# A two-layer sequence block on eight cores: earlier first constants, another order of the first loads, hT awaited channel by channel, one page in another place

### What does this kernel compute?

```python
# attention-like half, on layernorm(x); T = 2048, D = 1024, DM = 256, DF = 4096
h = rmsnorm(x, norm1_w)
local = causal_depthwise_conv(h, conv_w)              # 7 taps
decay = clip(sigmoid(h @ Wdecay + bdecay), 0.05, 0.95)
updates = sigmoid(h @ Wgate + bgate) * h
state = cumsum(updates / max(cumprod_shifted(decay), 1e-7)) * cumprod(decay) * state_scale
mem = ((h @ Wk) @ M.T) @ Wmem * mem_scale
mixed = x + concat([local, state, mem]) @ Wc + bc     # Wc is 3D x D
ff = silu(rmsnorm(mixed) @ Wg) * (rmsnorm(mixed) @ Wup) @ Wdown
x1 = x0 + layernorm(mixed + ff)
# second half, on layernorm(x1): 8 experts, top 2 by sigmoid score, H = 512, and one shared expert
expert_out = sum over the top 2 of gate * (gelu(x @ W1[e] + b1[e]) @ W2[e] + b2[e])
y = x1 + layernorm(expert_out + gelu(x @ Ws1 + bs1) @ Ws2 + bs2)
```

### What does the change do?

- The three constants n1w, bd_c and bg_c are loaded ahead of x on SyncE's queue and counted on the semaphore of the first two; ScalarE's first hT waits for these five and no longer for all 14 later constants. The later ones are awaited by the first scaled_state.
- TensorE no longer waits for all 8 chunks of hT at the head of a block. Each matmul waits for its own chunk (for two at least), and turn_x fills the banks in the order 0, 1, 2, 3 in place of 2, 3, 0, 1.
- The second block of x is loaded once Wc2V has landed, and no longer once Wc3V has.
- Wc1V and Wc2V have a semaphore each, and block 0 mixes the first ten terms of tiles 0 and 1 (locT and kT) before it waits for Wc2V.
- In every other block the first parts of mix are as before; the split of the last tile, where turn_x of the next block is put in, is after term 12 in place of 9.
- The first h2Tin of the second stage is loaded ahead of the first five chunks of the ring, on the same queue.
- Page 4 of W1 and page 12 of W2 change places in SBUF: page 4 is loaded at the end of the feed-forward part, page 12 where page 4 was, later. Of the casts of pages, five in place of four stand in block 6 and three in place of four in block 7.

```diff
--- before.py
+++ after.py
@@ -46,7 +46,8 @@
-MIX = [(0, 0, 16), (1, 0, 10), (0, 16, 18), (1, 10, 18), (2, 0, 18), (3, 0, 9), (3, 9, 18)]
+MIX = [(0, 0, 16), (1, 0, 10), (0, 16, 18), (1, 10, 18), (2, 0, 18), (3, 0, 12), (3, 12, 18)]
+MIX_FIRST = [(0, 0, 10), (1, 0, 10), (0, 10, 18)] + MIX[3:]
@@ -254,9 +255,9 @@
         page_at = [at_p + 8 * KB * i for i in range(4)]
-        page_at += [top + 40 * KB, top + 48 * KB]
+        page_at += [at_g + 24 * KB, top + 48 * KB]
         page_at += [top + 8 * KB * i for i in (2, 3, 4, 0, 1)]
-        page_at += [at_g + 16 * KB, at_g + 24 * KB] + [at_z + 8 * KB * i for i in range(3)]
+        page_at += [at_g + 16 * KB, top + 40 * KB] + [at_z + 8 * KB * i for i in range(3)]
         page = [Region(nc, a).take(f"page{i}", [P, E * H], BF16) for i, a in enumerate(page_at)]
@@ -280,7 +281,7 @@
         x1L = [Region(nc, at_c + 4 * KB * i).take(f"x1L_{i}", [P, D]) for i in range(5)]
-        xsP = Region(nc, page_at[4]).take("xsP", [P, DC, FT], BF16)
+        xsP = Region(nc, page_at[12]).take("xsP", [P, DC, FT], BF16)
@@ -332,7 +333,7 @@
         wz_in = [sem(f"wz_in{i}") for i in range(2)]
-        wk_in = sem("wk_in"); wmem_in = sem("wmem_in"); wc_in = sem("wc_in")
+        wk_in = sem("wk_in"); wmem_in = sem("wmem_in"); wc_in = [sem(f"wc_in{i}") for i in range(2)]
         x_land = [sem(f"x_land{i}") for i in range(8)]
@@ -454,23 +455,23 @@
-            for dst, src in ((eye_f[:], eye_i), (cw_c[:], cw_i)):
+            for dst, src in ((eye_f[:], eye_i), (cw_c[:], cw_i), (n1w[:], n1w_i), (bd_c[:], bd_i), (bg_c[:], bg_i)):
                 sp.dma_start(out=dst, in_=src).then_inc(eye_in, 16)
                 load_x(tt)
-            for dst, src in ((n1w[:], n1w_i), (n2w[:], n2w_i), (bd_c[:], bd_i), (bg_c[:], bg_i), (sscol[:], ss_i),
+            for dst, src in ((n2w[:], n2w_i), (sscol[:], ss_i),
                              (mscol[:], ms_i), (rscol[:], rs_i), (bcb[:], bc_i), (wrev[:, 0], wrev_i),
                 sp.dma_start(out=dst, in_=src).then_inc(consts_in, 16)
-            w.wait_ge(wmem_in, 48)
+            w.wait_ge(wc_in[1], 16)
             for tt in range(TPF):
                 if F == NB - 1:
+                    load_h2T(0)
                     for n in range(RING):
                         load_chunk(n)
-                    load_h2T(0)
                 for G in range(F * TPF, (F + 1) * TPF):
@@ -523,8 +524,8 @@
             w.wait_ge(down_acc, 32 * NB)
+            load_page(4)
             load_page(11)
-            load_page(12)
             w.wait_ge(sh1_acc, 4)
@@ -532,7 +533,7 @@
             w.wait_ge(sh1_acc, 12)
-            load_page(4)
+            load_page(12)
             w.wait_ge(x1_ready, NT)
@@ -623,8 +624,8 @@
             pool.dma_start(out=Wc3V[:], in_=kcn(Wc[2 * D:3 * D, :])).then_inc(wmem_in, 16)
-            pool.dma_start(out=Wc1V[:], in_=kcn(Wc[0:D, :])).then_inc(wc_in, 16)
-            pool.dma_start(out=Wc2V[:], in_=kcn(Wc[D:2 * D, :])).then_inc(wc_in, 16)
+            pool.dma_start(out=Wc1V[:], in_=kcn(Wc[0:D, :])).then_inc(wc_in[0], 16)
+            pool.dma_start(out=Wc2V[:], in_=kcn(Wc[D:2 * D, :])).then_inc(wc_in[1], 16)
             pool.dma_start(out=gateW_b[:], in_=kcn(gateW)).then_inc(gateW_in, 16)
@@ -683,7 +684,7 @@
                     if F >= NB - 2:
-                        for i in range(4 * (F - NB + 2), 4 * (F - NB + 3)):
+                        for i in range(5) if F == NB - 2 else range(5, 8):
                             cast_page(i)
@@ -814,7 +815,7 @@
                 for p in range(4):
-                    b0 = (2, 3, 0, 1)[p]
+                    b0 = p
                     if F >= 1:
@@ -864,6 +865,10 @@
                 pt = pairs[tt % 2]
+                if F == 0:
+                    w.wait_ge(wc_in[0], 16)
+                    if k1 > 10:
+                        w.wait_ge(wc_in[1], 16)
                 if tt == 0:
@@ -911,7 +916,6 @@
             for F in range(NB):
-                w.wait_ge(hT_ready, DC * (F + 1))
                 for u, (kind, c) in enumerate(UNITS):
@@ -920,6 +924,7 @@
                             for kc in range(DC):
+                                w.wait_ge(hT_ready, DC * F + max(kc + 1, 2))
                                 i = pe.matmul(bank(b), wv[:, kc, c * P:(c + 1) * P], hT[:, kc, HP:HP + FT],
@@ -937,9 +942,8 @@
                     fold_memory()
-                    w.wait_ge(wc_in, 32)
-                for tt, k0, k1 in MIX:
-                    if (tt, k0) == (3, 9) and F + 1 < NB:
+                for tt, k0, k1 in MIX if F else MIX_FIRST:
+                    if (tt, k0) == (3, 12) and F + 1 < NB:
                         turn_x(F + 1)
@@ -1190,7 +1194,7 @@
                 v.memset(GF[i][:, :, E:E + 1], 1.0).then_inc(dve_setup, 1)
-            w.wait_ge(eye_in, 32)
+            w.wait_ge(eye_in, 16 * 5)
             v.tensor_copy(eye_b[:], eye_f[:]).then_inc(dve_setup, 1)
@@ -1247,7 +1251,7 @@
             block_stats(0)
-            w.wait_ge(consts_in, 16 * 14)
+            w.wait_ge(consts_in, 16 * 11)
             v.tensor_scalar_mul(n2w[:], n2w[:], float(np.sqrt(D))).then_inc(dve_setup, 1)
@@ -1554,7 +1558,7 @@
                         w.wait_ge(scan_ready, DC * F)
-                    s.activation(hT[:, c, HP:], bankb((2, 3, 0, 1)[c // 2], c % 2), AF.Identity,
+                    s.activation(hT[:, c, HP:], bankb(c // 2, c % 2), AF.Identity,
                                  scale=n1w[:, c:c + 1]).then_inc(hT_ready, 1)
```

### Where does the old version spend its time?

The page is one execution under the profiler, slowest core; times in us unless marked ns, Lnnn a source line. Parts: engine busy times, 40 slices in busy tenths (PEclk is TensorE's granted clock), DMA queues, the critical chain, the costliest instruction groups (busy, mean ns, idle before and its releaser), DMA issues.

```text
span 2603.4 us, 39980 instructions; the slowest of 8 cores (2586.8 to 2603.4 us)
## 1 busy us (share of the span) xinstructions
PE 2441.2 (94%) x14250; PEld 1150.1 (44%) x14250; DVE 1077.0 (41%) x1713; ACT 773.8 (30%) x1242; POOL 477.6 (18%) x718
## 2 busy tenths in 40 slices
PE   4799999999999999999999999999999899999775
PEld 2344444444444444444444444444444455444321
DVE  4566677676111413314124242341331441255356
ACT  3356555545210111201102112011120444444332
POOL 2011111101000200101102011020110344354334
PEclk9999999999999999999999999999999999999987
DMA  9688889788744696795967968777685765699897
GB/s 162 122 125 140 138 150 152 120 118 142 239 147 160 224 235 208 215 234 198 233 209 236 208 211 240 205 258 249 216 263 194 254 175 161 187 282 291 241 296 265
DMA packets 152525, 527.48 MB, mean 203 GB/s; under 512 B 17415, under 2 KB 65159, under 8 KB 121232
## 3 DMA queue, kind: packets, MB, share of 16 engines
q1 hardware_dynamic: 64656, 354.14, 42.8%
q0 software_dynamic: 87392, 168.69, 33.4%
q10 hardware_dynamic: 288, 2.10, 0.3%
HBM read 471.76 MB, written 160.43 MB: 243 GB/s over the span
## 4 chain that ended last, share of the span: by engine, by line
PE 73%; DMA 9%; DVE 7%; issue 5%; ACT 3%; POOL 2%; SPq 1%; another core or an unknown queue 0%; DVEq 0%; POOLq 0%; ACTq 0%
PE pp L1001 34%; PE pp L1026 17%; PE pp L923 5%; PE pp L1130 4%; PE pp L881 4%; PE pp L1105 3%; DMA scr_y<-yev,DST 3%; DVE cd L1235 1%; DVE st_f L1242 1%; PE pp L810 1%; DMA h2Tin<-scr_h2T 1%; DMA yb2L<-scr_y 1%; ACT hn L1548 1%; PE pp L1087 1%; DVE bns L1208 1%
## 5 line engine op out<-in xcount | busy, mean ns | idle before, releaser
L1001 PE MATMUL pp<-h2Tin,ring 128*128 128x512 bf16 x4096 | 889.2, 380 | 5.8 <-DMA h2Tin<-scr_h2T 5.8
L1001 PEld LDWEIGHTS pp<-h2Tin,ring 128*128 128x128 bf16 x4096 | 401.0, 98 | 489.0 <-issue 9.6
L1669 ACT ACTIVATE slu<-pp 128x512 f32<-128x512 f32 x256 | 153.0, 598 | 1030.7 <-PE pp L1001 1028.2
L1026 PE MATMUL pp<-ring,gT 128*128 128x512 bf16 x2048 | 443.4, 379 | 0.0
L1449 DVE TENSOR_TENSOR gT<-slu,pp 128x512 bf16<-128x512 f32 x256 | 176.1, 688 | 571.1 <-PE pp L1001 562.4
L1026 PEld LDWEIGHTS pp<-ring,gT 128*128 128x128 bf16 x2048 | 199.7, 98 | 239.8
L1461 DVE TENSOR_TENSOR zb<-zb,pp 128x512 f32<-128x512 f32 x64 | 44.0, 688 | 374.6 <-PE pp L1026 374.6
L715 POOL TENSOR_SCALAR rz<-mvz 128x1 f32<-128x1 f32 x32 | 7.1, 221 | 898.8 <-DVE mvz L1292 898.8
L1130 PE MATMUL pp<-page,hgT 128*128 x624 | 150.0, 384 | 17.4 <-ACT yev L1698 15.6
L1105 PE MATMUL pp<-page,xgT 128*128 x624 | 149.9, 384 | 0.0
L923 PE MATMUL pp<-hT,WdV 128*128 128x512 bf16 x512 | 125.8, 390 | 21.6 <-ACT hT L1557 9.9
(11 more groups left out here) (211 smaller groups left out, 2552.6 us busy)
## 6 DMA issues: line engine op xcount, KB each, us to landing
ring<-scr_w SPq DMA_DIRECT2D x192, 1024.0 KB, 8.3
xr<-x SPq DMA_DIRECT2D x32, 512.0 KB, 8.6
scr_mix<-xr SPq DMA_DIRECT2D x32, 512.0 KB, 5.0
scr_e<-W POOLq DMA_DIRECT2D x16, 1024.0 KB, 42.4
zb<-scr_mix POOLq DMA_DIRECT2D x32, 512.0 KB, 14.4
xb<-x POOLq DMA_DIRECT2D x32, 512.0 KB, 9.4
scr_x<-zb POOLq DMA_DIRECT2D x32, 512.0 KB, 6.9
page<-scr_e SPq DMA_DIRECT2D x16, 1024.0 KB, 8.8
```

Of the source, the lines that this page charges most:

```text
L1001: i = pe.matmul(bank(2 * (fc % 2) + kind), wv[:, kc, (fc % 4) * P:(fc % 4 + 1) * P], src[:, kc, :], start=(kc == 0), stop=(kc == DC - 1))
L1026: i = pe.matmul(bank(4 + tt), gT[:, 8 * q + fc, tt * P:(tt + 1) * P], wv[:, fc, :], start=(q == 0 and fc == 0), stop=(q == 3 and fc == 7))
L1669: s.activation(slu[fc % 2][:], bank(2 * (fc % 2)), AF.Silu).then_inc(silu_ready, 1)
```

### How long did it take before?

| | |
|---|---|
| median time | 2587.94 us (2587.8 to 2590.82, 3 runs) |
| the profiled execution | 2605.13 us, span of its slowest core 2603.4 us |
| cores of the profiled execution | 2586.8 to 2603.4 us |
| TensorE (PE) busy | 2441.2 us, 94% of the span |
| VectorE (DVE) busy | 1077.0 us, 41% |
| ScalarE (ACT) busy | 773.8 us, 30% |
| TensorE busy from 0 to 40 us | 3.41 us |
| TensorE busy from 40 to 100 us | 47.64 us of 60 |
| TensorE busy from 100 to 620 us | 496.25 us of 520 |
| TensorE busy from 620 to 2000 us | 1373.94 us of 1380 |
| TensorE busy from 2000 to 2603 us | 519.97 us of 603 |
| mean busy share of the DMA engines, 0 to 40 and 40 to 100 us | full in both |

### What was expected?

The prediction took TensorE, busy 94% of the span, as the bound. Its terms, 11 us at the start, 5 in blocks 1 to 7, 5 for h2Tin and 1 for page 4, made 22 us: 2566 us, range 2555 to 2578.

### Faster or slower?

New time over old: 0.9931, so faster.

| | before | after |
|---|---|---|
| median of 20 runs each | 2592.26 us | 2573.88 us |
| ratio of after to before | | 0.9931, 95% interval 0.9911 to 0.9951, some 18 us faster |
| profiled execution | 2605.13 us | 2570.19 us |
| spans of its cores | 2586.8 to 2603.4 us | 2545.5 to 2568.4 us |
| TensorE busy, slowest core | 2441.2 us (94%) | 2431.7 us (95%) |

The two profiled executions differ by 34.9 us, the medians by 18.4: that of before was slower than its median, that of after a little faster. So the two traces show where waits went, but their difference overstates the gain. The ratios, here and in the experiments, and the medians given beside them there, leave out the executions in which the cores of a die ran at a lower clock.

What follows compares the result with a forecast made beforehand.

Steps and rivals of the forecast that it cites:

- A wait that goes away is worth its length.: Whole kernel: TensorE is busy 94% of the span, so each wait of its own removed saves its length; 22 us together.
- Earlier constants start TensorE 8 us earlier, worth 5 us when the memory is folded.: Block 0's head: x lands about 2 us later, first decay matmuls start some 8 us earlier, fold_memory comes 5 us earlier.
- The weight of the key, WkV, takes back part of it.: Block 0's key matmuls: WkV lands at 48.7 us, so about 3 us of the 8 us earlier start are lost.
- Mixing no longer waits for Wc2V, which has 9 us of other terms ahead of it and lands a few microseconds earlier; the start gains 11 us.: Block 0's mixing: the 6.86 us wait for Wc2V goes; with 5 us from the head, less 1 for x, 11 us.
- The feared delay through x's second block: Strongest way to end slower: x's second block, issued near 99 us, holds VectorE's first adding and block 1 15 us or more.
- Three more terms ahead of the transposes: 5 us in blocks 1 to 7.: Blocks 1 to 7: three more mixing terms (1.3 us) ahead of turn_x, against 8.5 us of waits for hn, gain 5 us.
- The rows of the feed-forward part, h2Tin, ahead of the ring: 5 us.: Feed-forward part: TensorE's 5.8 us wait for h2Tin, which stood behind five chunks, goes; 5 us gained.
- Page 4: 1 us.: Page 4 comes earlier against a wait of 2.2 us; 1 us gained, since the last W2 page stays where it was.

### Why was the prediction right, and where its terms were off?

The forecast was 2566 us, 22 us below the 2588 us then known; the change made the kernel about 18 us faster (2592.3 to 2573.9 us, ratio 0.9931, interval 0.9911 to 0.9951). **The main cause is that TensorE stands still less in the first stage, in two places.** In block 0 the mixing stood 5 to 7 us for the last weight, Wc2V; this weight now lands at 90.6 in place of 98.8 us (medians over the cores), because the second block of x is loaded behind it and no longer beside it. At the head of each later block TensorE stood for normalised rows (hn), 8.5 us in all from block 1 to block 7; now three more terms of mixing stand ahead of its transposes, these waits are 4.4 us, and no wait for hT comes in their place, since each matmul needs only its own chunk of hT. Block 1 comes 11 us earlier than in three runs that left the start as it was, the stretch from block 1 to block 7 is 8 to 10 us shorter than in the kernels without the wait for single chunks, and at the end of the feed-forward part the lead is 19 to 22 us. With x's second block and the mixing order alone the ratio to before was 0.9946 (0.991 to 0.9981) and block 1 came 6 us earlier; with the wait for single chunks and the later split alone the ratio was 0.9941 (0.9899 to 0.9983) and blocks 1 to 7 took 444 us in place of 448 to 450. The two ratios come to 14 and 15 us, more together than the whole change; against other kernels of the same chip the two medians are 5 to 6 and 9 to 11 us lower. The other parts measured alone could not be told from no change.

Point by point:

- **"A wait that goes away is worth its length."** This step was too low. Idle times were followed by a granted clock of half the full one for 3 to 14 us: from 90 to 110 us the mean was 0.83 in the kernel before and 1.00 after. In one block 32 transposes behind a wait of 2.36 us took 3.28 us in place of 1.95. From block 1 to block 7 the half clock cost 7.4 us of busy time before, 5.2 to 6.0 in the kernels with one part alone and 3.5 after; from the first decay matmul to block 1's key 5.4 before and 1.7 us after. The Trainium skill, in "TensorE: Matmul & The Clock Gate", section "Why this matters for your kernels", warns of idle gaps between bursts of matmuls, which put the clock back to half rate. The trace agrees: the granted clock was 0.57 of full from 282 to 286 us, behind that wait of 2.36 us.
- **Earlier constants start TensorE 8 us earlier, worth 5 us when the memory is folded.** The start was 5.0 us earlier (34.90 against 39.93 us), and the constants were not the reason. Three loads of 4 KB ahead of x moved hn from 21.9 to 26.8 us, 4.8 us later where 2 were forecast. The third of them took 8.9 us to land while the large weights ran on GpSimd's queue, and x, issued 1.4 us later than before, landed 4.8 us later (21.4 in place of 16.6 us). VectorE, which waited for all five constants, took up its set-up work only at 11.9 us in place of 4.9; but it stood for x again behind that, so that x and not this wait set the time of hn. With the constants behind x again, the changed kernel's ratio was 0.9912 (0.987 to 0.9954), no loss, and in its trace block 1 came 1.5 us later. The early start came from the wait for single chunks: with it and the split alone, constants behind x, TensorE started on hT at 35.5 us, as in the changed kernel (medians over the cores; 39.7 before), and the key of block 0 ran at 50.4 us in place of 54.0. The Trainium skill says in "DMA: Bandwidth & Descriptors", section "Issuing engines are not separate DMA queues", that the queues of different engines run on the same DMA engines; the trace agrees, with a DMA share of 0.83 from 4 to 6 us and full from 6 us on, and 8.9 us for 4 KB.
- **The weight of the key, WkV, takes back part of it.** Right: on the slowest core the key matmuls waited 3.2 us for WkV, which landed at 51.4 us (forecast 48.7); on two others 0.9 and 1.6 us, on the rest not at all.
- **Mixing no longer waits for Wc2V, which has 9 us of other terms ahead of it and lands a few microseconds earlier; the start gains 11 us.** Right in size: block 1's key ran at 134.4 us, 13.2 us earlier than in the profile before and 11 us earlier than in three runs that left the start as it was (145.5 to 145.7). Of the two reasons given, the second did nearly all of it: Wc2V landed 8 us earlier. It then came at most 1.8 us after the mixing had begun, and on three cores not after it, so that beginning on ten other terms can have saved no more than that; with this part alone Wc2V landed before the mixing on all cores. The new order of loads gave 6 us alone. The other 5 us need both parts of the change: with the wait for single chunks alone Wc2V hid the earlier start, and mixing still began at 96.8 us. The feared delay through x's second block did not come: VectorE stood 8.75 us for it at 95.7 us, and its first adding still waited for TensorE's products, not for x.
- **Three more terms ahead of the transposes: 5 us in blocks 1 to 7.** The mechanism was incomplete and the size too low. The split alone moves the wait: 6.0 us less for hn, 6.7 us more for hT on one core, ratio 0.9982 (0.9955 to 1.0009). With the wait for single chunks it gains: the stretch took 439.8 us in place of 452.0, 8.8 of it in idle time and 3.9 in the clock. Part of that lies in the profile of before, which was slower than its median; against the other kernels without the wait for single chunks (447.8 to 449.6 us) it is 8 to 10. Only 4 to 5 of these are shown to be this part's, for with it alone the stretch took 444.2 us. And of the 8.8 us of idle time only 4.1 are waits for hn; 5.4 are gaps that the profile puts down to issue, in which TensorE waited for nothing that it shows, and why they shrank is not known.
- **The rows of the feed-forward part, h2Tin, ahead of the ring: 5 us.** The wait of 5.8 us was that of one core; seven cores waited 2.7 to 5.8 us, one not at all, and the median gap there was 4 us. It goes, and a wait of 0.9 us for gT comes on every core where it goes. But alone this part measured 0.9986 (0.995 to 1.0021), and the wait was also gone without this part, on all cores, in the kernel with the pages exchanged alone, which also has one cast fewer in the last block.
- **Page 4: 1 us.** The wait moved from W1 to W2: 5.3 us of both kinds per core before, 4.5 after. Next to nothing, as forecast.

The terms that were too low (clock, blocks 1 to 7) and those too high (constants, h2Tin) nearly cancelled. The total was nearer than its parts, and that is luck. What stays open: the third stage, from its first expert matmul to the end, took 550.9 us in the profile before and 540.5 after, and 541 to 553 in the other kernels, mostly with the same code; this was not attributed. Nor were the issue gaps, 9 to 15 us from block 1 to block 7, depending on the kernel. Whether the wait for single chunks gains as much with the old split stays open too: it was not run.

### What carries over to other kernels?

Read a wait of TensorE together with the granted clock behind it: over six blocks with 24.7 us of idle time the half clock cost 7.4 us more, and one wait of 2.4 us cost 1.3 us more in the transposes behind it. Moving work ahead of a hand-over gains only if what comes after the hand-over can start on the first piece; a wait for a whole tile turns the gain into another wait. When a wait for a weight goes away, look whether the weight came earlier or the work before it grew: here moving another load from beside it brought it 8 us earlier, and the new order of work could hide no more than 1.8 us. A tiny load ahead of a large one is not free when the DMA engines are filling up: three loads of 4 KB put the landing of x 4.8 us later.

### What did the runs show of the hardware?

- A load of 4 KB (bg_c) issued at 2.9 us landed 8.9 us later once the weight loads ran beside it; n1w, issued at 1.9 us, took 2.6 us.
- Where TensorE had waited 2.4 us for hn, the granted clock was 0.57 in the 4 us behind it (282 to 286 us).
- With 2 MB of x loading beside the weights, Wc2V (2 MB, issued at 9.4 to 9.5 us) landed at 96.7 us in the median over the cores; with x's second block behind it, on the same chip, at 90.4 us.
